# Softmax bytes of a quantized attention turned two to a word and widened on GpSimd, and the router worked in groups of four tiles

## What was changed

ScalarE writes the bytes of a unit densely. The DMA transposes 16-bit words that hold two neighbouring keys, so 128 x 1024 words a unit in place of 128 x 2048. GpSimd copies the turned bytes to bf16, even and odd keys into separate blocks (pool_widen), and the matmuls with v read that; v is laid out by even and odd keys to match. The 1024 offset, its correction matmuls, the column sums of v and the preset of the words are gone. The turned words have four buffers, the bf16 blocks three, and the matmuls with v run at i - 7. The layer norm's inverse root, before on GpSimd, runs on VectorE. The router runs for four tiles at once on 128 x 4 x 32 elements (groups of 4, 4, 4, 3 and 1 tiles), and the scattering DMAs of a group are spread over later slots.

```diff
-                            if kt % 2 == 0:
-                                tensor.matmul(bank(7)[:, cols], minus_offset[:], v_corr[:, kt // 2, cols],
-                                              start=False, stop=False)
...
+                        tensor.wait_ge(s_wide, v + 1)
...
-                            ins = tensor.matmul(bank(7)[:, cols], pT[:, v % NB, kt, :], v_int[:, kt, cols],
+                            ins = tensor.matmul(bank(7)[:, cols], pT[:, v % NB, kt // 2, kt % 2, :], v_int[:, kt, cols],
...
-                            bytes_of[:, a % NW, half * (T // 2):(half + 1) * (T // 2), 0:1],
+                            words[:, a % NW, half * (T // 2):(half + 1) * (T // 2)],
...
-                    if a >= NB:
-                        sync.wait_ge(s_pv, a - NB + 1)
-                    sync.dma_start_transpose(pT[:, a % NB, :, :], word_f16[:, a % NW, :]).then_inc(s_turn[a % NB], 16)
+                    if a >= NP:
+                        sync.wait_ge(s_wide, a - NP + 1)
+                    sync.dma_start_transpose(pairs_T[:, a % NP], word_pairs[:, a % NW]).then_inc(s_turn[a % NP], 16)
...
+        def pool_widen(u):
+            gpsimd.wait_ge(*turned(u))
+            if u >= NB:
+                gpsimd.wait_ge(s_pv, u - NB + 1)
+            gpsimd.tensor_copy(pT[:, u % NB].rearrange("p c s q -> p c q s"), bytes_T[:, u % NP]).then_inc(s_wide, 1)
...
-            gpsimd.memset(words[:], 0x6400).then_inc(filled, 1)
...
+                if 0 <= i - LAG_C < U:
+                    pool_widen(i - LAG_C)
...
+        GROUPS = [(t0, min(G, NT - 1 - t0)) for t0 in range(0, NT - 1, G)] + [(NT - 1, 1)]
+        GAPS = [8] * (len(GROUPS) - 2) + [4, 2]
...
+        def routes(slot):
+            for g, (t0, n) in enumerate(GROUPS):
+                o = slot - first_slot(t0 + n - 1) - CLOSE
+                if 0 <= o < 44 + GAPS[g] * K * n:
+                    yield g, t0, n, o
...
                 elif s == 14:
-                    vector.wait_ge(v_eps, t + 1)
-                    vector.tensor_scalar(r.bitcast(I32), v.bitcast(I32), 1, None, ALU.arith_shift_right).then_inc(seed1, 1)
+                    dve.then(vector.tensor_scalar(r.bitcast(I32), v.bitcast(I32), 1, None, ALU.arith_shift_right))
+                elif 15 <= s <= 21:
+                    newton(dve.then, vector, s - 15, r, v, small[:, 2:3], rstd_s)
```

More of the change, by code:

```diff
@@ L19 @@
 ROUND = 1.5 * 2.0 ** 23
-OFFSET = 1024.0
 class InOrder:
@@ L287, in pe_setup @@
                     for m in range(4):
+                        first_key = (2 * g + m // 2) * 2 * P + m % 2
                         for c in range(C):
                             ins = tensor.transpose(tb[:, (2 * m + c) * P:(2 * m + c + 1) * P],
-                                                   vTi[:, c, (4 * g + m) * P:(4 * g + m + 1) * P], ident_b[:])
+                                                   vTi[:, c, first_key:first_key + 2 * P - 1:2], ident_b[:])
                     ins.then_inc(v_mm4, 1)
[L292 to L302, removed]
                 if n > 0:
@@ L367, in dve_setup @@
             vector.memset(q4[:], 0.0).then_inc(q4_clear, 1)
-            dve.then(vector.memset(ones_b[:], 1.0))
             vector.wait_ge(ld_x, 16)
@@ L423, in dve_setup @@
                                              ALU.mult).then_inc(wp_scaled, 1)
[L424 to L439, removed]
                 if n > KEYS:
@@ L449, in dve_turn_item @@
             if n == KEYS:
+                vector.wait_ge(slots_clear, 16)
                 vector.wait_ge(v_gone, 1)
@@ L458, in build @@
         close_scope()
-        NB, NW, MR = 4, 3, 8
-        words = sb("words", [P, NW, T], U16)
-        pT = sb("pT", [P, NB, NT, P], F16)
+        NW, NP, NB, MR = 3, 4, 3, 8
+        room = sb("room", [P, (NW + NP) * T // 4 + NB * T // 2])
+        words = room[:, 0:NW * T // 4].bitcast(U8).rearrange("p (b t) -> p b t", b=NW)
+        word_pairs = room[:, 0:NW * T // 4].bitcast(U16).rearrange("p (b t) -> p b t", b=NW)
+        pairs_T = room[:, NW * T // 4:(NW + NP) * T // 4].bitcast(U16).rearrange("p (b c q) -> p b c q", b=NP, q=P)
+        bytes_T = room[:, NW * T // 4:(NW + NP) * T // 4].bitcast(U8).rearrange("p (b c q s) -> p b c q s", b=NP, q=P, s=2)
+        pT = room[:, (NW + NP) * T // 4:].bitcast(BF16).rearrange("p (b c s q) -> p b c s q", b=NB, s=2, q=P)
         hmax = sb("hmax", [P, MR, 4])
@@ L472, in build @@
         small = sb("small", [P, 8])
[L473 to L480, removed]
+        G = 4
+        logit = sb("logit", [P, G, E])
+        relu = sb("relu", [P, G, E])
+        w1, w2, w3, w4 = (sb(f"w{n}", [P, G, E]) for n in range(1, 5))
+        choose = sb("choose", [P, G, E + 8])
+        chosen = sb("chosen", [P, G, E + 8])
+        top = sb("top", [P, G, 8])
+        top4 = sb("top4", [P, G, 8])
+        mask_b = sb("mask_b", [P, G, E], BF16)
         heads_out = xn
         U = NT * H
-        LAG_X, LAG_V = 3, 6
-        bytes_of = words[:].bitcast(U8).rearrange("p b (t two) -> p b t two", two=2)
-        word_f16 = words[:].bitcast(F16)
+        LAG_X, LAG_C, LAG_V = 3, 6, 7
         half_a, half_b = bank(2)[:, 0:D], bank(2)[:, D:2 * D]
-        filled, fillers = sem("filled"), sem("fillers")
+        fillers = sem("fillers")
         s_mm, s_max, s_two, s_neg, s_bias, s_sc, s_exp, s_pv = (
             sem(n) for n in ("s_mm", "s_max", "s_two", "s_neg", "s_bias", "s_sc", "s_exp", "s_pv"))
-        s_turn = ring("s_turn", NB)
+        s_turn = ring("s_turn", NP)
+        s_wide = sem("s_wide")
         n_sum, n_rec, n_max, n_out = (sem(n) for n in ("n_sum", "n_rec", "n_max", "n_out"))
-        heads_mm, heads_s, out_mm, x2_s, mv_s, v_eps, seed1, rstd_s, xn_s = (
-            sem(n) for n in ("heads_mm", "heads_s", "out_mm", "x2_s", "mv_s", "v_eps", "seed1", "rstd_s", "xn_s"))
+        heads_mm, heads_s, out_mm, x2_s, mv_s, rstd_s, xn_s = (
+            sem(n) for n in ("heads_mm", "heads_s", "out_mm", "x2_s", "mv_s", "rstd_s", "xn_s"))
         x2T_mm, x2T_s, logit_mm, logit_s = (sem(n) for n in ("x2T_mm", "x2T_s", "logit_mm", "logit_s"))
@@ L546, in pe_post @@
                     ins.then_inc(logit_mm, 1)
[L547 to L555, removed]
+            for g, t0, n, o in routes(slot):
+                if o == 38:
+                    tensor.wait_ge(mask_s, g + 1)
+                    if g > 0:
+                        tensor.wait_ge(load_s, t0)
+                        tensor.wait_ge(key_s, g)
+                    if t0 + n == NT:
+                        tensor.wait_ge(logit_s, NT)
+                    ranks = half_b[:, 0:n * E].rearrange("p (n e) -> p n e", n=n)
+                    tensor.matmul(ranks, before[:], mask_b[:, 0:n], start=True, stop=False)
+                    for m in range(n - 1):
+                        tensor.matmul(ranks[:, m + 1:n], ones_sq[:],
+                                      mask_b[:, m:m + 1].broadcast_to([P, n - 1 - m, E]), start=False, stop=False)
+                    tensor.matmul(ranks, ones_sq[:], load[:].unsqueeze(1).broadcast_to([P, n, E]),
+                                  start=False, stop=True).then_inc(rank_mm, 1)
         def pe_score(out, u, k0):
@@ L591, in pe_attention @@
                         cols = slice(h * HD, (h + 1) * HD)
[L592 to L595, removed]
+                        tensor.wait_ge(s_wide, v + 1)
+                        if half == 0 and h == 0 and t > 0:
+                            tensor.wait_ge(n_out, t)
                         for kt in range(half * NT // 2, (half + 1) * NT // 2):
-                            ins = tensor.matmul(bank(7)[:, cols], pT[:, v % NB, kt, :], v_int[:, kt, cols],
+                            ins = tensor.matmul(bank(7)[:, cols], pT[:, v % NB, kt // 2, kt % 2, :], v_int[:, kt, cols],
                                                 start=(kt == 0), stop=(kt == NT - 1))
-                            if kt % 2 == 0:
-                                tensor.matmul(bank(7)[:, cols], minus_offset[:], v_corr[:, kt // 2, cols],
-                                              start=False, stop=False)
                         if half == 1:
@@ L616, in act_post @@
                                 half_a.rearrange("p (c t) -> p c t", c=C)).then_inc(x2T_s, 1)
-                elif s == ROUTE + 2:
-                    scalar.wait_ge(absl_s, t + 1)
-                    scalar.activation(w2[:], w1[:], ACT.Exp).then_inc(exp_s, 1)
+            for g, t0, n, o in routes(slot):
+                if o == 2:
+                    scalar.wait_ge(absl_s, g + 1)
+                    scalar.activation(w2[:, 0:n], w1[:, 0:n], ACT.Exp).then_inc(exp_s, 1)
         def act_attention():
-            scalar.wait_ge(filled, 1)
             for i in range(U + LAG_V):
@@ L656, in newton, with helper_post @@
                     then(alu.tensor_tensor(y, y, t1, ALU.mult))
-        def helper_post(q, alu, t, s):
+        def helper_post(q, alu, g, t0, n, o):
             then = q.then
[L660 to L671, removed]
```

(155 more changed lines are left out.)

32 lines of the change are left out of this document (10 added, 22 removed).

## The computation

```python
# x: 16 x 128 x 256 (2048 tokens), ctx: 2048 x 256, 16 heads of 16
xl = layernorm(x)
q, k, v = heads(xl @ Wq + bq), *heads(ctx @ Wkv + bkv)       # q scaled by 1/4
q, k = fq_sym(q, axis=-1), fq_sym(k, axis=-1)                # int8 steps per row
v = fq_sym(v, axis=2)                                        # int8 steps per channel
attn = softmax(q @ k.T)                                      # 2048 x 2048 per head
attn = round(attn / s) * s      # s = rowmax / 255: one unsigned byte per key
x = x + tanh(g0) * (heads_joined(attn @ v) @ Wp + bp)
# mixture of experts on layernorm(x): 32 experts, 4 per token
score = sqrt(softplus(h @ router_w.T)); idx = top_k(score + bias, 4)
out = sum over the 4 experts of share * swiglu(h) @ down, plus a shared expert
x = x + tanh(g1) * out
```

## The kernel as it stood

| | |
|---|---|
| median of 3 runs | 1303.0 us (1300.68 to 1304.94) |
| the profiled execution's own time | 1300.56 us |
| its span in the trace | 1299.3 us |
| busy over the span: TensorE, VectorE, ScalarE, GpSimd | 79%, 77%, 62%, 43% |
| busy from 300 to 900 us: VectorE, ScalarE, GpSimd | 84.4%, 78.5%, 40.2% |
| the chain that ended last: the transposing DMA (pT<-words) | 26% of the span |
| granted TensorE clock, mean | 0.915 |

### Profiler output for the unedited kernel

One profiled execution on the slowest core, in us unless ns is written; L12 is line 12 of the kernel. 1 busy time (PEld: TensorE's weight loads), 2 busy tenths in 40 slices (PEclk: granted clock), 3 DMA queues, 4 the chain that ended last, 5 costly groups with the idle time before them and its releaser, 6 DMA issues.

```text
span 1299.3 us, 28123 instructions
## 1 busy us (share of the span) xinstructions
PE 1028.4 (79%) x9983; PEld 614.9 (47%) x9983; DVE 998.6 (77%) x2226; ACT 804.8 (62%) x1455; POOL 555.1 (43%) x1387
## 2 busy tenths in 40 slices
PE   4978688989889888888788798877886389999700
PEld 2555344544445444444444454444444267888500
DVE  5679798989889787888788887877773677666743
ACT  0455598978778787788688787866773034555200
POOL 9163301434443353344334433434334265554476
PEclk9989699989899899999999998989896689999955
DMA  4000099999999999999999999999999035555344
GB/s 163 9 1 1 1 179 174 205 165 180 185 182 182 160 166 188 178 174 199 154 189 182 171 172 170 180 155 164 166 168 250 7 110 147 163 163 154 103 130 125
DMA packets 569085, 192.19 MB, mean 148 GB/s; under 512 B 540163, under 2 KB 558979, under 8 KB 568692
## 3 DMA queue, kind: packets, MB, share of 16 engines
q1 hardware_dynamic: 558418, 167.05, 72.2%
q0 software_dynamic: 9712, 20.95, 6.3%
q10 hardware_dynamic: 818, 2.39, 0.5%
HBM read 39.16 MB, written 16.96 MB: 43 GB/s over the span
## 4 chain that ended last, share of the span: by engine, by line
PE 32%; DMA 30%; DVE 18%; ACT 9%; POOL 6%; issue 5%; DVEq 0%; ACTq 0%; POOLq 0%
DMA pT<-words 26%; PE banks L559 11%; DVE hmax L825 8%; ACT words L635 7%; PE banks L988 7%; PE banks L1002 3%; DMA pT<-y_rows,y_i 3%; PE banks L597 2%; POOL pT L1226 2%; PE banks L968 2%; PE banks L534 1%; DMA x_sb<-in_x 1%; PE banks L274 1%; PE banks L600 1%; DVE root_t L376 1%
## 5 line engine op out<-in xcount | busy, mean ns | idle before, releaser
L825 DVE TENSOR_REDUCE hmax<-banks 128x1 f32<-128x512 f32 x1024 | 652.8, 682 | 97.7 <-PE banks L559 94.1
L635 ACT ACTIVATE words<-banks,nbias,sq 128x1024 uint8<-128x1024 f32 x512 | 615.2, 1205 | 173.0 <-DMA pT<-words 95.2
L559 PE MATMUL banks<-arena 128*128 128x512 bf16 x2048 | 566.6, 395 | 33.2 <-DVE hmax L825 25.0
L597 PE MATMUL banks<-arena,pT 128*128 128x16 bf16 x4096 | 231.3, 170 | 90.4 <-DMA pT<-words 89.7
L559 PEld LDWEIGHTS banks<-arena 128*128 128x128 bf16 x2048 | 166.4, 100 | 258.4 <-DVE hmax L825 167.4
L597 PEld LDWEIGHTS banks<-arena,pT 128*128 128x128 f16 x4096 | 211.0, 97 | 139.7 <-DMA pT<-words 118.6
L600 PE MATMUL banks<-v_corr,minus_offset 128*128 128x16 f16 x2048 | 202.4, 169 | 0.0
L600 PEld LDWEIGHTS banks<-v_corr,minus_offset 128*128 128x128 f16 x2048 | 167.6, 97 | 51.0 <-issue 4.7
L762 POOL TENSOR_TENSOR nb_t<-umax,neg_sq 128x2 f32<-128x2 f32 x128 | 25.1, 196 | 324.8 <-DVE umax L856 211.9
L1202 POOL DMA_INDIRECT pT<-x_norm,v_corr x95 | 93.9, 988 | 69.5 <-PE banks L968 61.7
L1043 ACT ACTIVATE words<-words 128x128 f32<-128x128 f32 x111 | 34.4, 309 | 128.9 <-DVE words L1070 128.9
(11 more groups left out here) (258 smaller groups left out, 1148.1 us busy)
## 6 DMA issues: line engine op xcount, KB each, us to landing
arena<-in_experts SPq DMA_DIRECT2D x33, 384.0 KB, 6.2
y_rows<-words SPq DMA_DIRECT2D x95, 128.0 KB
pT<-words SPq DMA_TRANSPOSE x256, 5.0
x2T<-in_ctxT ACTq DMA_DIRECT2D x1, 2048.0 KB, 9.8
x_sb<-in_x SPq DMA_DIRECT2D x1, 2048.0 KB, 14.6
x_norm<-xn SPq DMA_DIRECT2D x16, 128.0 KB, 2.5
out_y<-x_sb SPq DMA_DIRECT2D x16, 128.0 KB, 2.5
pT<-x_norm,v_corr POOLq DMA_INDIRECT x95, 3.1
```

The lines of the kernel that those rows point to most:

```text
L559: return tensor.matmul(out, qT[:, t, h, :], kT[:, h // 2, k0:k0 + 512], start=True, stop=True)
L597: ins = tensor.matmul(bank(7)[:, cols], pT[:, v % NB, kt, :], v_int[:, kt, cols], start=(kt == 0), stop=(kt == NT - 1))
L635: scalar.activation(bytes_of[:, a % NW, half * (T // 2):(half + 1) * (T // 2), 0:1], banks[:, b0:b0 + 2, :].rearrange("p m (n o) -> p (m n ...
L825: vector.tensor_reduce(hmax[:, u % MR, m:m + 1], bank(j % 2), AX.X, ALU.max).then_inc(s_max, 1)
```

## On the chip

New time over old: 2.378, so slower.

The kernel after took 3102.62 us (median of 4, 3101.09 to 3104.46) against 1303.97 us before (median of 4): a ratio of 2.378, 95% interval 2.368 to 2.388. It is 1,799 us slower, where 55 us faster had been forecast.

What follows compares the result with a forecast made beforehand. The transposing DMA was taken to bound the attention unit, with VectorE and ScalarE next. Sum: 1303 - 87 (shorter units) + 40 (router bursts) - 7 (setup) = about 1249 us; predicted 1248 us, between 1205 and 1300 us.

Steps and rivals of the forecast that it cites:

- GpSimd's widening: Copy of 2,048 elements per attention unit on GpSimd: about 1.9 us, at worst 2.44 us.
- the DMA was the limit: Attention: the transposing DMA, 65.1% of the chain of waits, bounds the unit; halved bytes take it from 3.2 to about 1.6 us.
- the correction matmuls: Attention on TensorE: 1.1% of the chain of waits; taking 2,048 matmuls off is worth little by itself.
- the price of the copy by count of elements: GpSimd's widening: from 610 ns for 512 elements, some 0.2 us of it fixed, to about 1.9 us for 2,048.
- The bad case named in the prediction: Widening from bytes with permuted output at two-input rate, about 3.6 us; kernel about 1540 us; slower in all had 0.14.
- the gain once the DMA is out of the way: Attention unit falls to 2.9 us, set by VectorE and ScalarE with waits: 256 x 0.34 = 87 us saved.
- a loss in the router bursts: In 11 units of each of four bursts, GpSimd's router operations make 4.1 us a unit; some 40 us lost with slack.
- GpSimd's sum with the widening: Per attention unit: widening, scattering DMAs 0.26 us and bias pair some 0.25 us make 2.4 us, under 2.9 us; bursts exceed it.
- as costed to a tenth: VectorE in an attention unit: maxima 2.55 us, 2.73 us with the small work.

## Looking back

### Why the prediction was wrong

**The main cause.** GpSimd's widening was costed at 1.9 us a unit, 2.44 us at worst, and took 9.3 us. It reads the turned bytes in order and writes the even keys to one block of 128 and the odd keys to the next, so the written elements alternate between two places 256 bytes apart. That write order is the cost: with only the loops of the copy turned, so that it writes neighbours and reads in steps of two bytes, a cast took 1.893 us and the kernel 1424 us, not 3103 us. Of the 1,799 us lost, 1,679 us are this. The type has no part: a plain bf16 copy into the same blocks took 9.303 us, a cast from 16-bit integers 9.302 us, and the kernel 3,102 and 3,107 us. Turning the loops also made the inner loop 128 elements long in place of two, so whether the jump of 256 bytes or the short run is what costs stays open.

**Right: the DMA was the limit, and the change removes that.** From 300 to 900 us its share fell from 1.06 to 0.55 with the widening left out, and to 0.16 after the change. The next limit stood close behind it, as the gain below shows. That the correction matmuls were no term of their own, no run tried alone.

**Wrong step: the price of the copy by count of elements.** The 1.9 us was scaled from a copy of 512 bf16 elements in 610 ns. That copy writes runs of 16 neighbours. Its rate, (610 - 190) / 512 = 0.82 ns an element beside some 190 ns fixed (a cast of two elements took 186 ns), holds where the output is contiguous: 1.89 us for 2,048. It does not carry over to an output scattered by single elements, which ran at (9,300 - 190) / 2,048 = 4.4 ns each. The bad case named in the prediction, a permuted output at the rate of GpSimd's operations with two inputs (3.6 us a cast, about 1,540 us in all), suspected the output among other things, but its price came from a row whose output was not scattered by single elements, and it stood far too low.

The Trainium skill, "GPSIMD Engine Reference", section 7 "Performance pitfalls for Q7 kernels", gives a penalty of about half more time an element for reads of SBUF with steps over 8 bytes. The runs here agree in so far as reading in steps of two bytes cost nothing (1.893 us with the step, 1.894 us without); the slow side here is a write that alternates over 256 bytes, 4.9 times as long, of which the page's line does not speak.

**Mis-sized: the gain once the DMA is out of the way.** The prediction took 2.9 us a unit (one head of a tile), 87 us saved in all, and counted a loss in the router bursts, where the router of four tiles runs at once, only for GpSimd's sum with the widening. With the widening left out the unit took 3.14 us from 300 to 900 us, against 3.24 us before, and the kernel 1268 us against 1303 us: 35 us. Before the first burst 2.9 us was nearly right: 2.99 us a unit from 200 to 380 us. But in the 60 us around a burst it was about 3.46 us, which is some 8 us more a burst (an estimate from these two), so the bursts slow the unit without the widening too. VectorE was busy 2.83 of the 3.14 us, as costed to a tenth; of the 0.31 us that it idled, the trace puts 0.12 us on maxima that waited for TensorE's scores (23.4 us in 191 units).

**Missing: GpSimd's copies hold VectorE.** Even with a cast of 1.89 us the kernel took 1424 us, slower than before, though GpSimd was busy only 412 of the 600 us from 300 to 900 us. The prediction had added up GpSimd's own work and compared it with the unit. But the change also moved the inverse root to VectorE, and some of its multiplications with two SBUF inputs were held while a GpSimd copy ran: one started 0.7 us into a cast and ended only near the end of the next cast, which had followed without a gap. After, VectorE's instructions from 1001 us (start, duration), then GpSimd's:

```profile
1001.37 0.69 DVE L817 TENSOR_REDUCE hmax<-banks 128x1 f32<-128x512 f32 x1 [0.53 <-PE banks L541]
1001.97 16.93 DVE L627 TENSOR_TENSOR small<-small 128x1 f32<-128x1 f32 x1
1018.94 0.16 DVE L628 TENSOR_TENSOR small<-small 128x1 f32<-128x1 f32 x1
1019.14 0.69 DVE L817 TENSOR_REDUCE hmax<-banks 128x1 f32<-128x512 f32 x1
```

```profile
1001.27 18.23 POOL L715 CAST room<-room 128x2048 bf16<-128x2048 uint8 x2
```

The 128 x 1 multiplication shows 16.93 us, from 1001.97 to 1018.90, and the next one like it 0.16 us. The two casts run from 1001.27 to 1019.50 in the merged row, 0.6 us past the multiplication's end; spans on GpSimd are rough. The layer norm's last operation on 128 x 256 elements, with one tensor input and two scalars per partition, was held as well: one ran from 1193.53 to 1210.34 us beside two casts from 1191.97 to 1210.20 us. With the multiplications of the inverse root rewritten to one tensor input, the kernel with a contiguous cast took 38 us less (1386 against 1424 us). The other 118 us over the run without the widening are not taken apart; the trace points at TensorE's wait for widened blocks, at the softmax denominators queued behind casts on GpSimd, and at the router bursts. For a burst the prediction had 4.1 us a unit; in the kernel with the rewritten multiplications the 60 us around a burst went at 4.2 to 4.4 us a unit, so this term was sized about right for a cast of 1.89 us.

The Trainium skill, "SBUF — State Buffer", section "Who interferes with whom", says that VectorE and GpSimd share a pair of SBUF ports under an exclusive lock, that a VectorE operation with two SBUF inputs contends with a GpSimd operation that reads SBUF, and that one with a single SBUF input, outside certain modes, does not. The trace agrees for the multiplications: beside casts of 1.89 us those with two inputs took up to 3,374 ns (825 ns in the mean for one line), and none with one input and a scalar more than 215 ns. The held operation on 128 x 256 elements has one tensor input; whether it ran in one of those modes, no run shows.

### What to carry to other kernels

Cost a GpSimd copy by its access pattern and not by its element count: let it write neighbours and put the step on the reading side, or in the matmul that reads the result (both took 1.89 us here against 9.3 us). Before work goes to an engine that looks idle, list what the other engines run beside it: what queues behind the new operation, and which VectorE operations it will hold (here some with two SBUF inputs, and one on 128 x 256 elements with a single tensor input). And when a limit is removed, size the gain by the next engine's busy time plus the idle time that its hand-overs leave, and do so in the slow stretches too, not by the busy time of the steady ones alone.

### What the runs showed of the hardware

A flat GpSimd cast of 128 x 2,048 elements from uint8 took 1,893 ns, close to what the rate of a bf16 copy gives; it took 9.30 us from bf16, uint16 and uint8 alike when the written bf16 elements alternated between two places 256 bytes apart. VectorE's xn operation on 128 x 256 elements (one tensor input, two scalars per partition) was held too: 403 ns without the widening, 10,401 ns in the mean after. TensorE's granted clock was 0.97 from 300 to 900 us with the widening left out and 0.59 after, near the lower of its levels (1.2 of 2.4 GHz), while it sat idle for the widened blocks; its score matmuls took 601 ns in the mean there instead of 394. GpSimd, busy 573 of those 600 us, set the pace all the same.
